# Down projection with 17 products of 128 rows per tile, and 71 expert tiles instead of 72

### Which function is being tuned?

```
# xt: 4096 x 256, E = 8 experts, F = 704, TOP_K = 2
scores = softmax(xt @ router_w)
expert_weights, expert_idx = top_k(scores, 2)
h = gelu(xt @ w1[e]) * (xt @ v1[e])          # 704 wide
y = h @ w2[e]                                # 704 -> 256
out = sum(expert_weights * y[chosen]) + bias
```

### What does the change do?

The chunk of 64 hidden columns is written twice into the 128 columns of the last chunk, where zeros stood. The rows of the down weights for this chunk are loaded twice too. In the high block the first 64 rows hold the high part H and the last 64 the low part raw - H; in the low block all 128 rows hold half of what the high block's high part is, H/2. Rows high times the first block give h_high x (H + L), and rows low times the second give h_low x H/2 twice, so that two products do what three did, and a tile has 17. One tile fewer is run (71), with the loops, the store counts and the end of the pipeline adapted. The diff, cut to its core:

```diff
@@ -45,6 +45,7 @@
 CAP = TOKENS + P
 SLOTS = EXPERTS * CAP + P
 TILES = 72
+RUN = 71
 LN_EPS, SUM_EPS = 1e-5, 1e-8
 
 
...
@@ -333,7 +335,9 @@
             src = w2[bass.ds(e, 1), :, :].rearrange("a f n -> (a f) n")
             eng.dma_start(w2_raw[:, 0:5 * D].rearrange("p (c n) -> p c n", c=5),
                           src[0:5 * P, :].rearrange("(c p) n -> p c n", p=P)).then_inc(arrived, 16)
-            eng.dma_start(w2_raw[0:FTAIL, 5 * D:6 * D], src[5 * P:FF, :]).then_inc(arrived, 16)
+            for half in range(2):
+                eng.dma_start(w2_raw[half * FTAIL:(half + 1) * FTAIL, 5 * D:6 * D],
+                              src[5 * P:FF, :]).then_inc(arrived, 16)
 
         PIECES = (slice(0, 2 * TT * 32), slice(2 * TT * 32, 2 * UNITS * 32))
 
...
@@ -592,7 +598,15 @@
                 w13_h, w13_l, w2_h, w2_l = slot_parts(n)
                 pool.wait_ge(s_wh, 2 * e + 2)
                 low(w13_l, w13_raw, w13_h, s_wl)
-                low(w2_l, w2_raw, w2_h, s_wl)
+                nc.gpsimd.tensor_scalar(w2_l[:, 5 * D:6 * D], f32(w2_h)[:, 5 * D:6 * D], 0.5, None,
+                                        ALU.mult).then_inc(s_wt, 1)
+                pool.wait_ge(s_disp, 16 * BATCH * TOPK * TT)
+                pool.wait_ge(s_wl, 2 * e + 1)
+                pool.wait_ge(s_wt, 2 * e)
+                nc.gpsimd.tensor_tensor(w2_h[FTAIL:P, 5 * D:6 * D], w2_raw[FTAIL:P, 5 * D:6 * D],
+                                        f32(w2_h)[FTAIL:P, 5 * D:6 * D], ALU.subtract).then_inc(s_wt, 1)
+                pool.wait_ge(s_wt, 2 * e + 1)
+                low(w2_l[:, 0:5 * D], w2_raw[:, 0:5 * D], w2_h[:, 0:5 * D], s_wl)
 
             def body(b):
                 if head(b):
...
@@ -634,7 +648,7 @@
                 last_use = pool.value_load(cumi[0:1, bass.ds(e - 2, 1)], min_val=1, max_val=TILES + 1)
                 pool.wait_ge(s_m2, last_use)
                 load_weights(pool, e, s_win2)
-                pool.wait_ge(s_win2, 48 * e - 48)
+                pool.wait_ge(s_win2, 64 * e - 64)
                 high(w13_h, w13_raw, s_wh)
                 high(w2_h, w2_raw, s_wh)
                 low_weights(e, n)
...
@@ -1235,9 +1249,12 @@
                 for c in range(FC):
                     w = tuple(big[:, bass.ds(at * SLOT + (2 * W13 + part * W2 + c * D), D)] for part in range(2))
                     rows_c = (hid_h[:, c // 3, c % 3, :], hid_l[:, c // 3, c % 3, :])
-                    for m, (still, moving) in enumerate(parts(rows_c, w)):
+                    pairs = parts(rows_c, w)
+                    if c == FC - 1:
+                        pairs = ((rows_c[0], w[0]), (rows_c[1], w[1]))
+                    for m, (still, moving) in enumerate(pairs):
                         last = mm(pXY[:, 1, 0:D], still, moving,
-                                  start=(c == 0 and m == 0), stop=(c == FC - 1 and m == 2))
+                                  start=(c == 0 and m == 0), stop=(c == FC - 1 and m == 1))
                 last.then_inc(s_m2, 1)
 
             pe.wait_ge(s_pad, 2)
...
@@ -1271,11 +1288,10 @@
                 for i in range(2, 5):
                     tile(turn * 6 + 2 * i, 0, turn * 3 + i)
                     tile(turn * 6 + (2 * i + 1), 1, turn * 3 + i)
-            tile(TILES - 2, 0, TILES // 2 - 1)
-            tile(TILES - 1, 1, TILES // 2 - 1, more=False)
-            down(TILES - 2)
-            hidden_transposed(TILES - 1)
-            down(TILES - 1)
+            tile(RUN - 1, 0, RUN // 2, more=False)
+            down(RUN - 2)
+            hidden_transposed(RUN - 1)
+            down(RUN - 1)
 
 
         @block.vector
...
@@ -1449,7 +1465,12 @@
                 w13_h, w13_l, w2_h, w2_l = slot_parts(0)
                 dve.wait_ge(s_wh, 2)
                 v.tensor_tensor(w13_l, w13_raw, f32(w13_h), ALU.subtract).then_inc(s_wl, 1)
-                v.tensor_tensor(w2_l, w2_raw, f32(w2_h), ALU.subtract).then_inc(s_wl, 1)
+                v.tensor_scalar(w2_l[:, 5 * D:6 * D], f32(w2_h)[:, 5 * D:6 * D], 0.5, None, ALU.mult).then_inc(s_wt, 1)
+                dve.wait_ge(s_wt, 1)
+                v.tensor_tensor(w2_h[FTAIL:P, 5 * D:6 * D], w2_raw[FTAIL:P, 5 * D:6 * D],
+                                f32(w2_h)[FTAIL:P, 5 * D:6 * D], ALU.subtract)
+                v.tensor_tensor(w2_l[:, 0:5 * D], w2_raw[:, 0:5 * D], f32(w2_h)[:, 0:5 * D],
+                                ALU.subtract).then_inc(s_wl, 1)
 
             def keep_residual(b):
 
...
@@ -1732,6 +1754,8 @@
                 dve.wait_ge(s_m1, j + 1)
                 if some(j):
                     dve.wait_ge(s_th, j)
+                v.tensor_tensor(hh_flat[:, FF:FC * P], p13[1][:, 1, FF // 2 - FTAIL:FF // 2],
+                                gg[:, 1, FF // 2 - FTAIL:FF // 2], ALU.mult)
                 v.tensor_tensor(hh[:, :, :], p13[1][:, :, 0:FF // 2], gg[:, :, :], ALU.mult).then_inc(s_mu, 1)
 
             def result(j, n, pair):
...
@@ -1756,12 +1780,16 @@
                     hidden_low(j)
 
             tiles(0)
-            with dve.Fori(1, TILES // 2 - 1) as pair:
+            with dve.Fori(1, RUN // 2 - 1) as pair:
                 tiles(pair)
-            gated(TILES - 1)
-            result(TILES - 2, 0, TILES // 2 - 1)
-            hidden_low(TILES - 1)
-            result(TILES - 1, 1, TILES // 2 - 1)
+            take_rows(RUN - 1, 0)
+            gated(RUN - 2)
+            result(RUN - 3, 0, RUN // 2 - 1)
+            hidden_low(RUN - 2)
+            gated(RUN - 1)
+            result(RUN - 2, 1, RUN // 2 - 1)
+            hidden_low(RUN - 1)
+            result(RUN - 1, 0, RUN // 2)
 
 
             def finish(b, n):

```

More of the change, by code:

```diff
@@ L304, in build @@
         s_win, s_win2 = sem("s_win"), sem("s_win2")
+        s_wt = sem("s_wt")
         s_xh, s_hdh = sem("s_xh"), sem("s_hdh")
@@ L456, in _ @@
             load_rows(1, 1)
-            with sp.Fori(0, TILES // 2 - 1) as pair:
+            with sp.Fori(0, RUN // 2 - 1) as pair:
                 for n in range(2):
@@ L460, in _ @@
                     load_rows(pair * 2 + (n + 2), n)
+            sp.wait_ge(s_tx, RUN - 2)
+            load_rows(RUN - 1, 0)
             sp.wait_ge(s_plan, 1)
@@ L648, in _ @@
             pool.wait_ge(s_wl, 2 * EXPERTS)
-            stores = pool.value_load(stores_i[0:1, 1:2], min_val=16, max_val=8 * TILES)
+            stores = [pool.value_load(stores_i[0:1, n:n + 1], min_val=16, max_val=8 * (RUN + 1 - 2 * n)) for n in range(2)]
             pool.wait_ge(s_yst[0], 16)
             for n in range(2):
-                pool.wait_ge(s_yst[n], stores)
+                pool.wait_ge(s_yst[n], stores[n])
+            pool.wait_ge(s_yst[0], 16)
             def gather(dst, which, b, arrived):
@@ L668, in _ @@
             for n in range(2):
-                pool.wait_ge(s_yst[n], 8 * TILES)
+                pool.wait_ge(s_yst[n], 8 * (RUN + 1 - 2 * n))
             for b in range(BATCH):
@@ L835, in group2 @@
                 if tail(b) and not head(b):
-                    act.wait_ge(s_win, 48)
+                    act.wait_ge(s_win, 64)
                     high_weights(0)
@@ L872, in _ @@
             over_batches(act, body)
-            act.wait_ge(s_win, 96)
+            act.wait_ge(s_win, 128)
             high_weights(1)
@@ L902, in _ @@
             tile(1, 1, True)
-            with act.Fori(1, TILES // 2 - 1) as pair:
+            with act.Fori(1, RUN // 2) as pair:
                 tile(pair * 2, 0, True)
                 tile(pair * 2 + 1, 1, True)
-            tile(TILES - 2, 0, True)
-            tile(TILES - 1, 1, False)
-            store_rows(TILES - 1, 1)
+            tile(RUN - 1, 0, False)
+            store_rows(RUN - 1, 0)
         @block.tensor
@@ L1713, in result_rows @@
                 did(v.tensor_scalar(stores_i[:, 0:1], cumf[:, EXPERTS - 2:EXPERTS - 1], 1.5, 0.5, ALU.add, ALU.mult))
-                v.tensor_scalar(stores_i[:, 1:2], stores_i[:, 0:1], 16.0, None, ALU.mult).then_inc(s_plan, 1)
+                did(v.tensor_scalar(stores_i[:, 1:2], stores_i[:, 0:1], float(RUN // 2), 16.0, ALU.min, ALU.mult))
+                v.tensor_scalar(stores_i[:, 0:1], stores_i[:, 0:1], 16.0, None, ALU.mult).then_inc(s_plan, 1)
             def take_rows(j, n):
```

### Where does the old version spend its time?

One profiled execution on the slowest core, in us unless ns is written; L12 is line 12 of the kernel. 1 busy time (PEld: TensorE's weight loads), 2 busy tenths in 40 slices (PEclk: granted clock), 3 DMA queues, 4 the chain that ended last, 5 costly groups with the idle time before them and its releaser, 6 DMA issues.

```text
span 1375.7 us, 39783 instructions
## 1 busy us (share of the span) xinstructions
PE 1213.4 (88%) x14648; PEld 1121.3 (82%) x14649; DVE 826.2 (60%) x2226; ACT 441.3 (32%) x805; POOL 590.0 (43%) x694
## 2 busy tenths in 40 slices
PE   4989999999899999999986369999999999999920
PEld 3878978888888787897875259999999999999920
DVE  5676877877878787787785723333333333333336
ACT  2444444434344343344432112222222222222200
POOL 3444456355654465555633220234151450507545
PEclk9999999999999999999996679999999999999965
DMA  4410021030030300302004311212122121214237
GB/s 161 136 51 4 2 88 47 2 101 32 10 124 2 101 33 2 126 7 86 33 2 144 121 46 40 98 37 98 38 101 101 38 101 61 78 38 134 91 116 250
DMA packets 70208, 99.14 MB, mean 72 GB/s; under 512 B 6544, under 2 KB 62496, under 8 KB 68816
## 3 DMA queue, kind: packets, MB, share of 16 engines
q1 hardware_dynamic: 51472, 58.25, 13.3%
q0 software_dynamic: 8256, 29.76, 6.3%
q10 hardware_dynamic: 10368, 9.44, 2.0%
HBM read 60.55 MB, written 36.88 MB: 71 GB/s over the span
## 4 chain that ended last, share of the span: by engine, by line
PE 75%; DVE 10%; POOL 6%; issue 5%; DMA 2%; ACT 1%; SPq 1%; POOLq 0%; DVEq 0%; ACTq 0%
PE pM L1239 11%; PE pA L950 11%; PE pA L1226 10%; PE pS L1226 10%; PE pA L967 9%; PE pY L1040 5%; PE pM L1081 4%; PE pS L972 4%; PE pY L1250 3%; DVE AT L1355 2%; POOL h L565 2%; PE pM L1071 1%; POOL YT L656 1%; PE pM L1206 1%; PE pM L1100 1%
## 5 line engine op out<-in xcount | busy, mean ns | idle before, releaser
L683 ACT ACTIVATE work<-pA 128x512 f32<-128x512 f32 x224 | 131.9, 596 | 235.1 <-PE pA L950 124.3
L1735 DVE TENSOR_TENSOR YT<-pS,YT 128x704 f32<-128x704 f32 x72 | 64.2, 891 | 200.6 <-ACT YT L892 200.6
L950 PE MATMUL pA<-hT_h,big 128*128 128x512 f32 x512 | 171.6, 401 | 4.5 <-DVE big L1537 2.4
L1239 PE MATMUL pM<-big,hT_h 128*128 x864 | 160.5, 286 | 6.4 <-issue 4.4
L1226 PE MATMUL pA<-big,hC_h 128*128 x576 | 147.4, 338 | 1.1 <-DVE hC_l L1722 1.1
L1239 PEld LDWEIGHTS pM<-big,hT_h 128*128 128x128 f32 x864 | 134.9, 189 | 12.4 <-issue 10.3
L1226 PE MATMUL pS<-big,hC_h 128*128 x576 | 139.3, 324 | 0.0
L1355 DVE STREAM_TRANSPOSE AT<-sm 32x256 f32<-32x256 f32 x256 | 111.2, 434 | 44.9 <-PE pY L1040 38.9
L892 ACT ACTIVATE YT<-pA 128x704 f32<-128x704 f32 x72 | 54.7, 760 | 210.6 <-PE pS L1226 210.6
L1239 PE MATMUL pM<-big,hT_l 128*128 x432 | 121.5, 281 | 0.0
L950 PEld LDWEIGHTS pA<-hT_h,big 128*128 128x128 f32 x512 | 96.7, 189 | 30.2 <-issue 4.9
(11 more groups left out here) (229 smaller groups left out, 2978.5 us busy)
## 6 DMA issues: line engine op xcount, KB each, us to landing
expert_rows<-zrow SPq DMA_DIRECT2D x8, 1152.0 KB, 6.9
YT<-dispatched_rows SPq DMA_DIRECT2D x72, 128.0 KB, 2.1
expert_rows<-YT ACTq DMA_DIRECT2D x72, 128.0 KB, 1.7
work<-w POOLq DMA_DIRECT2D x6, 1408.0 KB, 7.2
x_sb<-x SPq DMA_DIRECT2D x8, 512.0 KB, 7.4
xr<-x SPq DMA_DIRECT2D x8, 512.0 KB, 8.0
rows<-mod_rows SPq DMA_DIRECT2D x8, 512.0 KB, 8.4
x_after_attention<-x SPq DMA_DIRECT2D x8, 512.0 KB, 3.1
```

Source lines behind the costliest of these rows:

```text
L683: nc.scalar.activation(dst, src, ACT.Copy).then_inc(s_pe, 1)
L950: last = mm(pA[:, (KD + 7 * g + i) % 2, :], still, moving, start=(k == 0 and m == 0), stop=(k == KD - 1 and m == 2))
L1239: last = mm(pXY[:, 1, 0:D], still, moving, start=(c == 0 and m == 0), stop=(c == FC - 1 and m == 2))
L1735: v.tensor_tensor(hh[:, :, :], p13[1][:, :, 0:FF // 2], gg[:, :, :], ALU.mult).then_inc(s_mu, 1)
```

### How long did it take before?

| what | value |
|---|---|
| median of 3 runs | 1375.05 us |
| the profiled execution's own time | 1377.41 us |
| its span in the profile | 1375.7 us |
| TensorE busy | 1213.4 us (88%) |
| VectorE, ScalarE, GpSimd busy | 826.2, 441.3, 590.0 us |
| TensorE busy from 930 to 1030 us of the span | 99.22 of 100 us, granted clock 1.00 |
| up projection of the last tile begins | 1305.08 us |
| GpSimd's idle time before the gathers behind the last store | 24.75 us |
| first gather behind the last store | 1319.85 us |

### What did the forecast say?

TensorE was taken to bound the expert stage. 7 us for the dropped tile plus 2 for the product less 1 ahead of the stage made 8 us gained, from 1375.05 to 1367 us, range 1359 to 1371 us.

### Faster or slower?

The edit hardly moved the run time (-0.36%).

The changed kernel takes 1370.55 us (median of 6 runs, 1367.13 to 1373.27) against 1374.76 us for the kernel before: a ratio of 0.9964, with a 95% interval of 0.995 to 0.9979. That is 4.2 us gained, where 8 were forecast.

What follows compares the result with a forecast made beforehand.

Steps and rivals of the forecast that it cites:

- One tile, 7.0 us: Expert stage, TensorE: leaving out one tile gains 7.0 us.
- The price of the multiply, 0.14 us: VectorE, ahead of the gating multiply: the added 64-column multiply was estimated at 0.14 us.
- the quick tiles, which gain nothing: Tiles of 6.86 us, VectorE only 0.15 us ahead of the transposes: they gain nothing or lose 0.03 us.
- The slower outcome: If the short multiply costs 0.41 us, each tile waits about 0.25 us longer, 18 us over 71 tiles: 1387 us.
- the slower tiles keep 0.08 to 0.12 us each, about 2 us in all: Half the tiles, with 0.1 us or more extra slack, keep most of the dropped product's time: 0.03 us per tile.
- all 8.4 us: Down projection: one product of 0.118 us fewer in 71 tiles saves at most 8.4 us, which was not expected.
- The work ahead of the stage, 1 us lost: First expert's low halves: two more VectorE steps and one more transfer while TensorE waits, about 1 us lost.
- The end, unchanged: The end behind the last store stays as it is, since GpSimd has waits to spare.

Runs made afterwards that it cites:

- the first set of runs: The whole change against the kernel before: 1370.55 us against 1374.76; the second set repeated it beside the follow-up experiments: 1369.52 us against 1375.87.
- all five kernels looked at: The kernel before (72 tiles, 18 products), 1375.87 us; 71 tiles with 18 products, without or with second multiply, 1367.88, 1372.23; with 17, 1365.64, 1369.52.

### Why was the prediction right or wrong?

The direction and the range (1359 to 1371 us) held, the range by little: the changed kernel took 1370.55 us in the first set of runs and 1369.52 us in the second. The likeliest time, 1367 us, was 3.6 and 2.5 us too fast. The forecast was 7 us for the dropped tile, 2 us for the product in the slower tiles and 1 us lost ahead of the stage. The first held, the second was wrong, and the third is seen in part.

**The main cause of the measured outcome.** The whole gain is the dropped 72nd tile, and the 17 products bring nothing. With 71 tiles and all else as before the kernel took 1367.88 us, 8.0 us less than before (1375.87 us); with the 17 products and the second multiply on top it took 1369.52 us. Six tiles take 42.06 us in the one and 42.08 us in the other. Of the 0.71 us that six products fewer could save (6 x 0.118), half is lost in the slower tiles with or without the multiply. The other half is paid back by the 64-column multiply that the 17 products need, because that multiply lies between Gelu and the release of TensorE's transposes: a quick tile takes 6.87 us before, 6.75 us with 17 products and no second multiply, and 6.86 us with both. The multiply alone, added to 18 products, made the kernel 4.35 us slower (1372.23 us), and taking it from the whole change made it 3.9 us faster (1365.64 us).

**One tile, 7.0 us: right.** The kernel with one tile fewer and nothing else changed gained 8.0 us, with an interval (0.9915 to 0.996) that holds 7.0 us, and the pace of its other tiles was unchanged.

**The price of the multiply, 0.14 us: right.** The forecast took it from VectorE's operations of 256 and 768 columns; the rows as printed (0.41 us, 0.96 us, 0.08 us of overlap) give 0.12 us rather than 0.14. In the changed kernel it starts 0.14 us ahead of the large one (1164.75 and 1164.89), and VectorE then releases the transposes of the quick tiles, which gain nothing, as forecast. The slower outcome, a short multiply that costs 0.41 us, is ruled out by the same rows. The Trainium skill, page VectorE: DVE Perf Modes, section The TRN2 errata — SBUF-src ops pay a fixed extra latency per instruction, gives (N + 151) / 0.96 ns for an fp32 tensor_tensor add of N columns, checked there at 512 and 2048. From it comes an estimate of 224 ns for 64 columns and 891 ns for 704, and the trace agrees for these multiplies: 224 ns for the short one in the changed kernel and 891 ns for the large one before. That is the length of one operation; what the next one was delayed by is the 0.14 us of the trace, since the two overlap by 0.08 us.

**The step that failed: the slower tiles keep 0.08 to 0.12 us each, about 2 us in all.** The forecast took the extra slack of the slower tiles, where VectorE's multiply ends 0.22 us or more ahead of the transposes' first weight load (0.15 in the quick ones), for slack of VectorE, so that the product would be saved there. It isn't. The slower tiles take 6.95, 6.97 and 7.52 us before, 6.96, 6.97 and 7.54 us with 17 products and no second multiply, and 6.96, 6.97 and 7.56 us with both. Their down projection starts 4.94 to 5.01 us behind the end of the *preceding* tile's multiply, in all five kernels looked at, however many products there are (5.5 to 5.6 us where the loop turns). When that multiply ends 0.14 us later, the down projection starts later too: with the second multiply and 18 products the slower tiles take 7.08, 7.10 and 7.67 us. And when the product goes, what it gives is spent in a pause for issue ahead of the down projection (27 such waits of its weight loads instead of 9 in nine turns of the loop, with the second multiply and without it). The extra time of a slower tile was thus no slack. The term of 2 us gained measured as nothing: (42.08 - 42.06) / 6 x 71 is 0.2 us lost by the mean turns. By the medians the 17 products and their multiply together lost 1.6 us, which the runs hardly separate from zero. The distance is measured in every kernel; what sets it is open.

**Why not even the multiply-free kernel saves all 8.4 us.** With 17 products and no second multiply six tiles take 41.71 us, 0.35 us less, half of 6 x 0.118 = 0.71 us. The quick tiles drop from 6.87 to 6.75 us; the slower ones wait for the same distance as before and so keep their time from one up projection to the next.

**The work ahead of the stage, 1 us lost: seen in part.** The forecast had two more VectorE steps and one more transfer there. They put off the store of the tokens, which the first rows of the stage wait for: it is issued 7.35 us behind the start of the first expert's low halves in each of three traces with the doubled loads, and 6.20 to 6.21 us behind it in three without. But the store itself took 8.09 to 8.34 us in the former and 8.84 to 9.04 us in the latter, and gave most of it back. The first rows landed 29.6 to 30.7 us behind that start with the doubled loads, and 29.1 to 29.7 us without: 0.7 us later by the means, within the spread of three traces each. The start of the expert stage differed by up to 4 us between single executions of the kernels, so the medians can't price this term either.

**The end, unchanged: right.** GpSimd waited 17.58 us for the last store ahead of its second gathers, against 24.75 us before, about one tile less. From the start of the last up projection to the end of the span it was 70.5 us, against 70.9 us before.

### What carries over to other kernels?

Removing work from the busiest engine pays only where that work is on the way to the next release. Ask which instruction of another engine ends last ahead of each of its waits, and by how much; here a saving of 0.118 us in a quick tile stood against 0.14 us more on VectorE's way to the release, and nothing of it was left. And look at what follows at a fixed distance behind a release: slack that a slower tile seems to have may not be there, because its work starts at such a distance from the tile before it. Cross the parts of a change in separate kernels before believing its total; the simplest part alone, one tile fewer, did as well as the whole.

### What was not expected of the hardware?

TensorE was 99% busy in the changed kernel (98.91 us of 930 to 1030) at the full granted clock of 1.00, and still another engine's operation sets the length of its loop: with 18 products the added 0.14 us made six tiles 0.39 us longer (42.06 to 42.45 us). TensorE's next down projection starts 4.94 to 5.01 us behind the end of the preceding even tile's gating multiply in all kernels (5.5 to 5.6 us at the turn), while its own matmuls in between have no pause. Where the multiply ends late or a product is gone, a pause of about 0.1 us stands right ahead of that down projection. Between the two lie, by the code, 6 transposes, 2 transposes and 24 products, each a weight load and a matmul: 64 instructions. The Trainium skill, page TensorE: Matmul & The Clock Gate, section Architectural detail: the array is 16× 32×32, not 1× 128×128, gives TensorE an instruction queue that is 64 deep; no run here shows that this depth is what sets the distance, since none changed the number of instructions between the two.
